# Second layer of a fused four-layer kernel: paired tap products on VectorE, two adding DMAs, and work moved to GpSimd and ScalarE

### Which function is being tuned?

```python
x = x + _L0_conv_ref(_gn(x), ...)
x = x + _L1_conv_ref(_gn(x), L1_conv_w_kg, L1_conv_b_kg, L1_conv_w_pw, L1_conv_b_pw)
x = x + _L2_conv_ref(_gn(x), ...)
x = x + _L3_conv_ref(_gn(x), ...)

def _L1_conv_ref(x, w_kg, b_kg, w_pw, b_pw):   # G, K = 4, 3
    kernel = lax.conv_general_dilated(x, w_kg, (1, 1), ((1, 1), (1, 1)), feature_group_count=G, ...)
    kernel = (kernel + b_kg[None, :, None, None]).reshape(b, G, K * K, h, w)
    patches = jnp.stack([xp[:, :, i:i + h, j:j + w] for i in range(K) for j in range(K)], axis=2)
    patches = patches.reshape(b, G, c // G, K * K, h, w)
    out = (patches * kernel[:, :, None]).sum(axis=3).reshape(b, c, h, w)
    out = lax.conv_general_dilated(out, w_pw, (1, 1), 'VALID', feature_group_count=G, ...)
    return out + b_pw[None, :, None, None]
```

### What was edited?

VectorE's nine products a tile become four of two taps and one of one, each reading two neighbouring PSUM banks. GpSimd's first two sums of each tile become two DMAs that it issues and that add products 2-3 onto 0-1 and 6-7 onto 4-5; the two sums that are left run one tile later and write to buffers of their own. The low part of the columns is taken by GpSimd from a copy that ScalarE makes. The statistics come from a running sum that VectorE's update leaves and from squares by ScalarE, as the group norm before already had them. The last tile still takes all its taps straight into the pointwise matmul. TensorE's matmuls are the same ones in another order.

```diff
-BC_BANKS = 4
+SLOTS = 2
+TAP_PAIRS = (0, 2, 4, 6, 8)
+TAP_OPS = len(TAP_PAIRS)
...
+        pair_sum = [v.rearrange("p (k t) -> p k t", k=2) for v in (dft_flat[:, 2048:2048 + 2 * T], out_both)]
...
                 mm(bank[p][:, :], w_pw[:, :], prods[p][:, TAPS - 1, :], stop=False)
                 pe.wait_ge(S["sump_ready"], t + 1)
-                mm(bank[p][:, :], w_pw[:, :], prods[p][:, 0, :], start=False).then_inc(S["pw_ready"], 1)
+                mm(bank[p][:, :], w_pw[:, :], pair_sum[p][:, 0, :], start=False).then_inc(S["pw_ready"], 1)
+
+
+            def pointwise_taps(t, p, j):
+                for k in range(TAP_PAIRS[j], min(TAP_PAIRS[j] + 2, TAPS)):
+                    pointwise_tap(t, p, k)
...
+            def spread_taps(t, p, j):
+                k, g = TAP_PAIRS[j], TAP_OPS * t + j
+                pe.wait_ge(S["prod1_ready"], g + 1)
+                for i in range(k, min(k + 2, TAPS)):
+                    m = mm(bank[4 + 2 * (g % SLOTS) + i - k], tap_sel[:, i, :], hl[p][:, :])
+                m.then_inc(S["bc_ready"], 1)
+
             def tile1(t, p, seen, left):
-                for k in range(TAPS):
-                    if k == 0:
-                        pe.wait_ge(S["kl_ready"], t + 1)
-
-                    pe.wait_ge(S["prod1_ready"], TAPS * t + k + 1)
-                    mm(bank[4 + (TAPS * t + k) % BC_BANKS][:, :], tap_sel[:, k, :], hl[p][:, :]).then_inc(S["bc_ready"], 1)
-                    if not left and k >= BC_BANKS:
-                        pointwise_tap(t, p, k - BC_BANKS)
-                    if left and k in JOIN_AT:
-                        join_columns(t + 1, JOIN_AT.index(k))
-                    if left == 2 and k in BY_COLUMNS_AT:
-                        by_columns(t + 2, BY_COLUMNS_AT.index(k))
-                if seen:
-                    pointwise(t - 1, 1 - p)
+                pe.wait_ge(S["kl_ready"], t + 1)
+                spread_taps(t, p, 0)
+                if left:
+                    join_columns(t + 1, 0)
+                spread_taps(t, p, 1)
+                if left:
+                    join_columns(t + 1, 1)
+                    spread_taps(t, p, 2)
+                if seen == 2:
+                    pointwise(t - 2, p)
+                if not left:
+                    spread_taps(t, p, 2)
+                spread_taps(t, p, 3)
+                if left == 2:
+                    by_columns(t + 2, 0)
+                if not left:
+                    pointwise_taps(t, p, 0)
+                spread_taps(t, p, 4)
+                if left == 2:
+                    by_columns(t + 2, 1)
+                    by_columns(t + 2, 2)
             tiles(tile1)
-            for k in range(TAPS - BC_BANKS, TAPS):
-                pointwise_tap(TILES - 1, 1, k)
+            for j in (1, 2, 3):
+                pointwise_taps(TILES - 1, 1, j)
+            pointwise(TILES - 2, 0)
+            pointwise_taps(TILES - 1, 1, 4)
...
+            squares = [dft_flat[:, lo:lo + T] for lo in (3072, 3584)]
+
+            def keep_squares1(t):
+                act.wait_ge(S["x1_upd"], t + 1 + RING)
+                if t == 0:
+                    act.wait_ge(S["neg_ready"], 4)
+                    act.wait_ge(S["mv_ready"], 2)
+                if t >= 2:
+                    act.wait_ge(S["stats_done"], 2 * TILES + t - 1)
+                act.activation(squares[t % 2], px(t), ACT.Square, bias=neg_mean,
+                               accum_out=tile_sums[:, 1, t:t + 1]).then_inc(S["stats_done"], 1)
...
+            def keep_columns(t):
+                if t >= 2:
+                    act.wait_ge(S["bylow_ready"], t)
+                act.activation(col_kept, bank[2], ACT.Copy).then_inc(S["col_kept"], 1)
...
+                if t >= 3:
+                    keep_squares1(t - 3)
                 if left == 2:
                     high_columns(t + 2)
+                    keep_columns(t + 2)
             tiles(tile1)
+
+            keep_squares1(TILES - 3)
...
+            def low_columns(t):
+                pool.wait_ge(S["byhigh_ready"], t + 1)
+                pool.wait_ge(S["col_kept"], t)
+                pool.tensor_tensor(by_column[1][:, :, 1:W + 1], col_kept.rearrange("p (r w) -> p r w", r=ROWS),
+                                   by_column[0][:, :, 1:W + 1].bitcast(F32), ALU.subtract).then_inc(S["bylow_ready"], 1)
+
             def tile1(t, p, seen, left):
-                pr = prods[p]
-                for half in range(2):
-                    pool.wait_ge(S["prod1_ready"], TAPS * t + 4 * (half + 1) + BC_BANKS)
-                    lo = 4 * half
-                    pool.tensor_tensor(pr[:, lo:lo + 2, :], pr[:, lo:lo + 2, :], pr[:, lo + 2:lo + 4, :],
-                                       ALU.add).then_inc(S["addp_done"], 1)
-                pool.wait_ge(S["addp_done"], 3 * t + 2)
-                pool.tensor_tensor(pr[:, 0:2, :], pr[:, 0:2, :], pr[:, 4:6, :],
-                                   ALU.add).then_inc(S["addp_done"], 1)
-                pool.wait_ge(S["addp_done"], 3 * t + 3)
-                pool.tensor_tensor(pr[:, 0, :], pr[:, 0, :], pr[:, 1, :], ALU.add).then_inc(S["sump_ready"], 1)
-            tiles(tile1, TILES - 1)
+                pr, last = prods[p], prods[1 - p]
+                if left:
+                    low_columns(t + 1)
+                if left:
+                    pool.wait_ge(S["prod1_ready"], TAP_OPS * t + 2 + SLOTS)
+                    pool.dma_start(pr[:, 0:2, :], pr[:, 2:4, :], accum_op=ALU.add).then_inc(S["added_low"], 16)
+                if seen:
+                    pool.wait_ge(S["added_low"], 16 * t)
+                    pool.wait_ge(S["added_high"], 16 * t)
+                    if t >= 3:
+                        pool.wait_ge(S["pw_ready"], t - 2)
+                    pool.tensor_tensor(pair_sum[1 - p], last[:, 0:2, :], last[:, 4:6, :], ALU.add).then_inc(S["addp_done"], 1)
+                if left:
+                    pool.wait_ge(S["prod1_ready"], TAP_OPS * t + 4 + SLOTS)
+                    pool.dma_start(pr[:, 4:6, :], pr[:, 6:8, :], accum_op=ALU.add).then_inc(S["added_high"], 16)
+                if seen:
+                    pool.wait_ge(S["addp_done"], t)
+                    pool.tensor_tensor(pair_sum[1 - p][:, 0, :], pair_sum[1 - p][:, 0, :], pair_sum[1 - p][:, 1, :],
+                                       ALU.add).then_inc(S["sump_ready"], 1)
+            tiles(tile1)
...
+            def by_taps(t, p, j):
+                k, g = TAP_PAIRS[j], TAP_OPS * t + j
+                if t >= 2 and k == 8:
+                    dve.wait_ge(S["pw_ready"], t - 1)
+                if t >= 2 and k == 0:
+                    dve.wait_ge(S["addp_done"], t - 1)
+                taps = [win[t % WINS1][:, i // 3:i // 3 + ROWS, i % 3:i % 3 + W] for i in range(k, min(k + 2, TAPS))]
+                n = len(taps)
+                lo = 4 + 2 * (g % SLOTS)
+                dve.wait_ge(S["bc_ready"], g + 1)
+                if n == 2:
+                    source = bass.AP(taps[0].tensor, taps[0].offset,
+                                     [taps[0].ap[0], [taps[1].offset - taps[0].offset, 2], *taps[0].ap[1:]])
+                    dve.tensor_tensor(prods[p][:, k:k + 2, :].rearrange("p k (r w) -> p k r w", r=ROWS),
+                                      psum[:, T * lo:T * (lo + 2)].rearrange("p (k r w) -> p k r w", k=2, r=ROWS),
+                                      source, ALU.mult).then_inc(S["prod1_ready"], 1)
+                else:
+                    dve.tensor_tensor(prods[p][:, k, :].rearrange("p (r w) -> p r w", r=ROWS),
+                                      bank[lo].rearrange("p (r w) -> p r w", r=ROWS),
+                                      taps[0], ALU.mult).then_inc(S["prod1_ready"], 1)
...
                 dve.wait_ge(S["pw_ready"], t + 1)
                 dve.scalar_tensor_tensor(out=px(t), in0=bank[p][:, :], scalar=b_pw, in1=px(t),
-                                         op0=ALU.add, op1=ALU.add).then_inc(S["x1_upd"], 1)
-
-            def stats1(t):
-                dve.wait_ge(S["x1_upd"], t + 1 + RING)
-                tile_stats(t)
+                                         op0=ALU.add, op1=ALU.add, accum_out=tile_sums[:, 0, t:t + 1]).then_inc(S["x1_upd"], 1)
 
             low_columns(0)
             rest(0, 0)
@@ -1415,22 +1501,17 @@
 
 
             def tile1(t, p, seen, left):
-                if seen == 2:
-                    dve.wait_ge(S["pw_ready"], t - 1)
-                for k in range(TAPS):
-                    dve.wait_ge(S["bc_ready"], TAPS * t + k + 1)
-                    dve.tensor_tensor(prods[p][:, k, :].rearrange("p (r w) -> p r w", r=ROWS),
-                                      bank[4 + (TAPS * t + k) % BC_BANKS][:, :].rearrange("p (r w) -> p r w", r=ROWS),
-                                      win[t % WINS1][:, k // 3:k // 3 + ROWS, k % 3:k % 3 + W],
-                                      ALU.mult).then_inc(S["prod1_ready"], 1)
-                    if k == LOW_AT and left:
```

(74 more changed lines are left out.)

### Where does the old version spend its time?

How to read it: one execution, slowest core, us unless ns; L and a number is a source line. 1 busy time by engine, 2 the same in 40 slices (tenths; PEclk the granted TensorE clock), 3 DMA queues, 4 the chain that set the end, 5 groups by cost and what they waited for, 6 DMA issues and landing times.

```text
span 2382.6 us, 23949 instructions; the slowest of 8 cores (2377.3 to 2382.6 us)
## 1 busy us (share of the span) xinstructions
PE 1800.5 (76%) x6990; PEld 820.7 (34%) x6990; DVE 2219.6 (93%) x2218; ACT 1416.8 (59%) x2337; POOL 2028.6 (85%) x658
## 2 busy tenths in 40 slices
PE   4577777677777767777776777777479999799888
PEld 1122222222222222222222222222135555598776
DVE  4799999999999999999999999999979999799866
ACT  1666776777677777666777776676532222365433
POOL 1599999999999999999999999999959899665465
PEclk9788888888888888888888888888799999899999
DMA  5777776677777666777766677776610000000001
GB/s 166 122 116 108 116 120 100 102 114 120 107 112 125 99 102 114 118 108 115 121 101 101 110 122 108 111 126 101 105 42 1 0 0 1 1 13 13 12 27 45
DMA packets 121570, 205.31 MB, mean 86 GB/s; under 512 B 21728, under 2 KB 27104, under 8 KB 120544
## 3 DMA queue, kind: packets, MB, share of 16 engines
q1 hardware_dynamic: 120960, 203.18, 51.8%
q10 hardware_dynamic: 480, 0.60, 0.2%
HBM read 12.86 MB, written 4.19 MB: 7 GB/s over the span
## 4 chain that ended last, share of the span: by engine, by line
POOL 25%; issue 16%; PE 15%; DVE 15%; ACT 13%; SPq 9%; DMA 6%; ACTq 0%; POOLq 0%; DVEq 0%
PE bank L445 15%; POOL arena L1121 14%; SPq L372 9%; DVE arena L1309 5%; POOL over L1140 5%; DMA arena<-arena 5%; ACT bank L803 3%; DVE arena L1321 3%; POOL over L1143 3%; DVE v_part L1451 2%; ACT L882 1%; POOL over L1146 1%; ACT bank L885 1%; ACT arena L897 1%; ACT L808 1%
## 5 line engine op out<-in xcount | busy, mean ns | idle before, releaser
L1309 DVE TENSOR_TENSOR_SCAN arena<-bank,state,arena 128x512 f32<-128x512 f32 x1024 | 1224.9, 1259 | 3.3 <-ACT bank L803 2.0
L1121 POOL TENSOR_TENSOR arena<-arena 128x2048 f32<-128x2048 f32 x254 | 1145.0, 4538 | 3.1 <-DMA arena<-arena 3.1
L803 ACT ACTIVATE bank<-arena,small 128x512 f32<-128x512 f32 x1024 | 699.5, 688 | 417.6 <-DVE arena L1309 413.5
L445 PE MATMUL bank<-arena,w_early 128*128 128x512 f32 x960 | 544.3, 691 | 60.6 <-ACT arena L860 37.1
L1131 POOL TENSOR_TENSOR arena<-arena 128x2048 f32<-128x2048 f32 x96 | 433.9, 4519 | 85.8 <-ACT state L789 85.8
L445 PE MATMUL bank<-arena,w_c 128*128 128x512 f32 x704 | 394.2, 695 | 120.8 <-DVE arena L1329 120.3
L445 PE MATMUL bank<-arena,small 128*32 128x512 f32 x2048 | 294.2, 670 | 216.6 <-DVE arena L1321 207.5
L1321 DVE TENSOR_TENSOR arena<-arena,bank 128x2048 f32<-128x2048 f32 x159 | 359.8, 2263 | 14.3 <-PE bank L445 14.2
L445 PEld LDWEIGHTS bank<-arena,w_early 128*128 128x128 f32 x960 | 196.8, 220 | 415.9 <-issue 371.1
L445 PEld LDWEIGHTS bank<-arena,w_c 128*128 128x128 f32 x704 | 154.1, 224 | 316.2 <-issue 163.2
L445 PE MATMUL bank<-v_part,w_hl 128*128 128x256 f32 x1728 | 226.4, 291 | 13.9 <-DVE v_part L1451 13.7
(11 more groups left out here) (148 smaller groups left out, 1903.3 us busy)
## 6 DMA issues: line engine op xcount, KB each, us to landing
arena<-arena SPq DMA_DIRECT2D x512, 256.0 KB, 4.7
arena<-arena SPq DMA_DIRECT2D x764, 64.0 KB, 4.0
xres<-in_x SPq DMA_DIRECT2D x7, 1024.0 KB, 16.7
out<-arena SPq DMA_DIRECT2D x16, 256.0 KB, 2.0
arena<-over SPq DMA_DIRECT2D x32, 64.0 KB
arena<-in_w SPq DMA_DIRECT2D x2, 576.0 KB, 5.5
xres<-in_x SPq DMA_DIRECT2D x2, 512.0 KB, 25.0
arena<-in_conv_rows SPq DMA_DIRECT2D x1, 512.0 KB, 25.6
```

What stands on the lines that cost most here:

```text
L445: return pe.matmul(dst, lhs, rhs, start=start, stop=stop)
L803: act.activation(da_ps[i % DA_BANKS][:, :], delta_rep[h][:, d, :], ACT.Exp, scale=a_neg[:, QUADS * k + d:QUADS * k + d + 1]).then_inc(S["d ...
L1121: pool.tensor_tensor(chain[q % X_BUFS], du_rep[h], b_sb[g].unsqueeze(1).broadcast_to([C, QUADS, T]), ALU.mult).then_inc(S["drive_ready"], 1)
L1309: dve.tensor_tensor_scan(x, da_ps[i % DA_BANKS][:, :], x, state[:, QUADS * k + d:QUADS * k + d + 1], ALU.mult, ALU.add).then_inc(S["scan_r ...
```

### How long did it take before?

| | before |
|---|---|
| median of 3 runs | 2384.11 us |
| profiled execution, its own time | 2384.42 us |
| its span (slowest core) | 2382.6 us |
| VectorE, GpSimd, TensorE busy over the span | 93%, 85%, 76% |
| 1900 to 1950 us, inside the second layer: VectorE, GpSimd, TensorE, ScalarE busy | 48.15, 49.06, 49.03, 13.90 us of 50 |
| granted TensorE clock in that stretch | 1.00 |
| DMA engines busy in that stretch | 0.00 |

### What did the forecast say?

Once VectorE fell to 6.9 us, TensorE (about 7.4 us plus hitches) and GpSimd's DMA-and-add loop (near 7.9 us) were to bound the tile at 8.0 us; 32 tiles times 0.5 us saves 16 us: 2368 us, 8 in 10 between 2348 and 2415.

### Did it help?

Run time stayed within half a per cent, up by 0.5%.

| | before | after |
|---|---|---|
| median of the five runs of each that were taken | 2388.29 us | 2399.78 us |
| median without the executions left out below | 2384.11 us | 2397.14 us |
| profiled execution, its own time | 2384.42 us | 2397.14 us |
| its span | 2382.6 us | 2395.3 us |
| second layer, start of its first product to end of its last update | 1767.67 to 2050.36 us: 282.7 us | 1768.77 to 2062.10 us: 293.3 us |

The ratio after to before is 1.005, 95% interval 1.0028 to 1.0073: about 12 us slower, small but clear. Some executions show the cores of a die longer at a lower clock (two of the five before and two of the five after): the first row and the medians of the experiments hold them, while the second row, the ratios and the two times of the last experiment leave them out. The second layer alone is 10.6 us longer; before, it ends at about 2050 us, not at about 2030.

A forecast was written before the change was run, and what follows sets the result against it.

The forecast's parts named there:

- VectorE and GpSimd bound the layer before: Second layer's steady stretch: VectorE bounds at 8.49 us a tile, idle 6.2 us of 150; GpSimd as full, 6.6 idle.
- A paired product takes about 1.2 us and VectorE needs about 6.9 us a tile: VectorE, second layer: 1,024-element products take about 1.2 us, nine taps 5.5 us instead of 5.8; VectorE falls to 6.9 us.
- TensorE's own work is about 7.4 us a tile: TensorE, second layer: unchanged work of five long and fifteen short matmuls, short ones at 0.19 us, makes about 7.4 us.
- "plus hitches in order", and so 8.0 us a tile: TensorE, second layer: unsized hitches in order come on top of about 7.4 us; the tile was taken as 8.0 us.
- A 512 KB adding DMA lands in about 5.5 us, and the loop of DMA and add takes 7.9 us: GpSimd's second adding DMA waits for the previous tile's sum: 5.5 us latency and a 2.39 us add, near 7.9 us.
- The way to a slower kernel that the prediction called the strongest: A tile's two adding DMAs share engines and land in 8 us: loop 10.4 us, kernel about 2445 us; over 2% slower 0.13.
- Little happens at the layer's end: End of the second layer: nothing much added to the saving of 32 tiles times 0.5 us, 16 us.
- The range, 2348 to 2415 us: Whole kernel: 8 in 10 between 2348 and 2415 us around 2368; within 2% had 0.83.

The follow-up runs named there:

- the last experiment: Changed kernel with the ninth product's pointwise matmul moved before the first join and the sum's before the second; 2368.24 and 2368.53 us, two executions only.

### Why was the prediction wrong?

The prediction was 2368 us with a range of 2348 to 2415 us, a gain of 16 us. The kernel became about 12 us slower (ratio 1.005, interval 1.0028 to 1.0073). The time lay in the range; the direction was missed.

**Main cause.** TensorE stood still where its order of instructions put a wait with too little work ahead of it. The change put the last matmuls that make a tile's columns at the end of one tile and the matmuls that join their two parts at the start of the next, with only taps between them, while it made the low part pass through three instructions (0.60 us and 0.59 us on ScalarE, 1.18 us on GpSimd) in place of two. TensorE stood 0.66 us before the first join and 0.82 us before the second, 1.48 us of an 8.93 us tile. The tile had been 8.49 us before. Shown from two sides: moving one pointwise matmul of TensorE into the second gap, nothing else, brought the tile to 8.29 us and the kernel from 2397 to 2376.05 us; giving the low part back to VectorE alone, with TensorE's order left, brought it to 8.27 us and 2375.69 us. With a pointwise matmul ahead of each join the tile was 8.04 us and two executions took 2368.2 and 2368.5 us.

Step by step:

- *VectorE and GpSimd bound the layer before.* Right: they idled 6.2 and 6.6 us of 150. In the order before, two taps, the pointwise matmuls and the next tile's first two taps lay between the columns and the join of their high part, and TensorE did not wait there. It waited in other places, about 0.5 us a tile for VectorE's low part and 0.9 us for GpSimd's last sum (lines at the end of this section), but inside tiles that VectorE and GpSimd filled.
- *A paired product takes about 1.2 us and VectorE needs about 6.9 us a tile.* Right: 1,224 ns, and 4 x 1.224 + 0.685 + 0.757 + 0.751 + 0.083 = 7.17 us. VectorE's saving was real and went wholly into waiting for TensorE, 31.4 us in 150.
- *TensorE's own work is about 7.4 us a tile.* About right: 8.93 us less its two waits is 7.45 us, and the same subtraction with one matmul moved, or with the low part back on VectorE, gives 7.5 and 7.6 us. The sum took a short matmul at 0.19 us, its weight load; the weight loads of two short ones in a row took 0.46 us from start to start (1913.16 to 1913.62).
- *"plus hitches in order", and so 8.0 us a tile.* **This is the step that failed.** The hitches were given at most 0.6 us without following one. They were 1.48 us, and so the tile was 8.93 us, longer than the 8.49 us before. The diff had all that was needed: the sequence first taps, first join, second taps, second join right behind the matmuls by columns, and the list of instructions between PSUM and the second join. The path is about 2.7 us (last matmul by columns to the second join's load, 1909.9 to 1912.57) and the work in TensorE's order to cover it is seven short matmuls, 1.2 to 1.5 us.
- *A 512 KB adding DMA lands in about 5.5 us, and the loop of DMA and add takes 7.9 us.* Sized too long and not the limit: it landed in 4.6 us, about 0.9 us before the add that needs it started. Taking both DMAs out left the tile at 8.93 us and the kernel at 2392.91 us, ratio to the kernel before 1.0041 (1.0024 to 1.0057); some 4 us of the slower kernel went with the DMAs, 2.2 us of them in the second layer, where a product at its end waited 2.27 us with them and 0.75 us without. The way to a slower kernel that the prediction called the strongest, DMAs that land late and set every tile, was the wrong one. By the Trainium skill, page DMA: Bandwidth & Descriptors, section "Anatomy of one DMA — SWDGE (gpsimd) path", a DMA issued from GpSimd takes 2.0 us and its bytes over 436 kB/us, an estimate of 3.2 us for these 512 KB; the trace has 4.6 us from issue to landing with the add, and the trace decides.
- *Little happens at the layer's end.* Roughly so: 32 tiles at 0.44 us more would be 14 us, and the layer grew by 10.6 us, so its two ends gave back some 3 us. Why they did was not looked into.
- *The range, 2348 to 2415 us.* It held the time because it was wide to both sides of no change; the path to a time in its upper half was not the one that the prediction had in mind, so this was luck.

The waits of the changed kernel from 1850 to 2000 us (us in total, times, longest us) hold the whole reading:

```profile
DVE over L1469 <- PE psum L450: 31.4, 49, 1.0
...
PEld psum L450 <- POOL v_part L1189: 13.0, 16, 0.8
...
PEld psum L450 <- ACT v_part L968: 10.5, 16, 0.7
```

VectorE waits for TensorE, and TensorE waits for GpSimd and for ScalarE once a tile each. The waits of TensorE's loads in the kernel before, same stretch (of the 15.2 us one wait is 6.9 us):

```profile
PEld bank L445 <- DVE v_part L1383: 15.2, 18, 6.9
PEld bank L445 <- POOL over L1146: 12.0, 14, 1.0
```

### What carries over to other kernels?

When work is taken off the two fullest engines, write down the next engine's instructions in order and, for each one that waits, how much work stands between it and what starts the path it waits for; a path through three engines (2.7 us here) needs as much independent work ahead of the wait in that engine's order. Moving one matmul was worth 0.64 us a tile, while about 1.2 us less of load on VectorE had brought nothing. An engine with modelled ends that shows 93% busy over a stretch can be the limit: look at its starts.

### What did the runs show of the hardware that was not expected?

GpSimd's sums read longer right behind its own DMA issues, but not because DMAs are under way. From 1850 to 2000 us with the adding DMAs:

```profile
L1204 POOL TENSOR_TENSOR arena<-over 128x1024 f32<-128x1024 f32 x17 | 45.3, 2666 | 0.0
...
L1210 POOL TENSOR_TENSOR arena<-arena 128x512 f32<-128x512 f32 x17 | 27.0, 1589 | 0.0
...
L1189 POOL TENSOR_TENSOR v_part<-arena,v_part 128x512 fp32r<-128x512 f32 x16 | 19.0, 1187 | 5.1 <-ACT arena L979 5.1
...
L1207 POOL DMA_DIRECT2D over<-over x17 | 15.0, 883 | 11.6 <-DVE over L1469 11.6
```

With the DMAs left out the two sums took 2,457 and 1,273 ns instead of 2,666 and 1,589 ns. Each of them starts about 0.27 us before the record of the issue ahead of it ends (issue 1908.82 to 1909.69, sum from 1909.42). The subtraction (L1189) stands behind no issue and runs while a DMA is under way (1911.33 to 1912.51, issue at 1908.82, landing 4.6 us later), and it took 1,187 ns with the DMAs and 1,189 ns without. So the extra time goes with the issue; that the records merely overlap is likely and not shown. What the DMAs cost GpSimd is therefore read from its busy time: 111.4 us of 150 with them and 80.9 us without, 1.8 us a tile. Two DMAs in place of two adds of 2.39 us freed GpSimd of 4.78 us and cost these 1.8 us.

VectorE's running sum came nearly free. The two groups of the update, same stretch:

```profile
L1485 DVE SCALAR_TENSOR_TENSOR xres<-psum,small,xres 128x512 f32<-128x512 f32 x17 | 12.8, 751 | 0.6
...
L1485 DVE DVE_READ_ACCUMULATOR xres<-psum,small,xres 128x1 f32 x17 | 1.4, 83 | 0.0
```

The update went from 739 to 751 ns, and a second record of 83 ns reads the sum out, in place of 680 ns of statistics. The Trainium skill, page VectorE: DVE Perf Modes, section "Two Vector instructions with no wait between them", says that an instruction which also writes its accumulator is two instructions; the trace agrees, with those 83 ns.
